# Edge walks: the constant term as block products behind the scan, and another spread of the dense pairs

**Trace summary.** The page is one execution under the profiler, slowest core; times in us unless marked ns, Lnnn a source line. Parts: engine busy times, 40 slices in busy tenths (PEclk is TensorE's granted clock), DMA queues, the critical chain, the costliest instruction groups (busy, mean ns, idle before and its releaser), DMA issues. The chain is left out here.

```text
span 3396.3 us, 47154 instructions
## 1 busy us (share of the span) xinstructions
PE 2598.2 (77%) x11513; PEld 1636.7 (48%) x11513; DVE 2209.7 (65%) x8375; ACT 2001.7 (59%) x4380; POOL 1432.5 (42%) x1505
## 2 busy tenths in 40 slices
PE   5878677787668799999993667888888887775740
PEld 2455445555546645454542224555556555553520
DVE  6656777888977633333346547988888887786630
ACT  1779777767776545555546556666666665553510
POOL 6577665464426400000000006474646464554466
PEclk8889888989888999999995668899999998776875
DMA  4667554555656533333338555554545454333311
GB/s 96 193 194 217 147 162 136 168 168 170 194 171 186 166 118 136 136 136 135 134 120 241 191 194 161 159 159 149 157 151 163 147 160 139 103 105 102 92 57 41
DMA packets 528606, 505.66 MB, mean 149 GB/s; under 512 B 57710, under 2 KB 389589, under 8 KB 528250
## 3 DMA queue, kind: packets, MB, share of 16 engines
q1 hardware_dynamic: 477166, 416.41, 38.4%
q0 software_dynamic: 47184, 85.73, 9.9%
q10 hardware_dynamic: 4028, 0.99, 0.1%
HBM read 247.20 MB, written 260.19 MB: 149 GB/s over the span
## 5 line engine op out<-in xcount | busy, mean ns | idle before, releaser
L1760 POOL DMA_INDIRECT h_G<-step_tab,row_i x294 | 290.9, 990 | 493.9 <-DMA step_tab<-l_NR 255.2
L1760 POOL DMA_INDIRECT h_M<-step_tab,row_i x294 | 280.3, 953 | 198.0 <-PE h_P L1864 99.3
L789 PE MATMUL a_PA<-a_H,w 128*128 128x512 f32 x504 | 278.7, 684 | 92.7 <-ACT a_H L946 89.9
L1509 DVE TENSOR_SCALAR b_Y<-b_BP,col 128x512 f32<-128x512 f32 x148 | 111.1, 751 | 351.3 <-PE b_BP L1463 351.3
L208 ACT ACTIVATE l_ln_sd<-l_ln_mv,lneps 128x8 f32<-128x8 f32 (+1 forms) x136 | 41.0, 301 | 419.5 <-DVE l_ln_mv L2066 372.3
L1491 ACT ACTIVATE b_Z<-b_BQ,bn 128x512 f32<-128x512 f32 x148 | 115.0, 777 | 257.3 <-PE b_BQ L1455 257.0
L1463 PE MATMUL b_BP<-b_Z,w 128*128 128x512 f32 x592 | 266.3, 593 | 0.0
L2102 DVE TENSOR_TENSOR_SCAN h_T<-keep,h_T,h_P 128x512 f32<-128x512 bf16 x196 | 223.3, 1139 | 47.2 <-PE h_P L1864 33.7
L1551 POOL TENSOR_TENSOR b_d<-b_d,neghalf 128x1 f32<-128x1 f32 x1 | 0.6, 573 | 592.2 <-DVE b_d L1542 592.2
L270 POOL DMA_INDIRECT h_G<-msg_tab,row_i x147 | 142.5, 969 | 212.3 <-issue 111.0
L955 ACT ACTIVATE a_H<-a_PA,col 128x512 f32<-128x512 f32 x252 | 161.9, 668 | 88.6 <-PE a_PA L789 88.1
(11 more groups left out here) (355 smaller groups left out, 6702.3 us busy)
## 6 DMA issues: line engine op xcount, KB each, us to landing
b_HI<-hin_tab SPq DMA_DIRECT2D x148, 256.0 KB, 2.8
y_tab<-b_Y SPq DMA_DIRECT2D x148, 256.0 KB, 2.0
l_Y<-y_tab SPq DMA_DIRECT2D x148, 256.0 KB, 3.6
l_X<-x_tab SPq DMA_DIRECT2D x148, 256.0 KB
x_tab<-a_X SPq DMA_DIRECT2D x112, 256.0 KB
hin_tab<-a_HI SPq DMA_DIRECT2D x112, 256.0 KB
a_XR<-in_x SPq DMA_DIRECT2D x97, 256.0 KB, 4.4
out_rows<-l_O SPq DMA_DIRECT2D x97, 256.0 KB, 2.3
```

The source lines that it names most:

```text
L789: nc.tensor.matmul(PA[b][:, 0:nt * P], w[:, :], h[b][:, 0:nt, :].rearrange("p t d -> p (t d)"), start=True, stop=True).then_inc(done, 1)
L1760: pool.indirect_dma_start(out=GR_[i % 2][b][:, k, :], out_offset=None, in_=table[:, :], in_offset=bass.IndirectOffsetOnAxis(ap=row_i[:, t ...
```

**Timings so far.**

- median of three runs: 3402.19 us
- profiled execution: 3398.04 us, span 3396.3 us
- PE, DVE, ACT, POOL busy, share of the span: 77%, 65%, 59%, 42%
- first gather of walks 0, 1 and 2 issued at: 2041.60, 2207.04 and 2372.83 us
- DVE busy in the 50 us from 2450 to 2500: 45.41 us
- PE busy in the same stretch: 44.70 us
- POOL busy in the same stretch: 33.07 us

**Computes.**

```python
# layer 3: h = relu(layernorm(x)); six times, h starting as below
agg = segment_sum(h[src], dst)             # 12,500 edges
message = relu((agg / max(deg, 1)) @ W_h.T + b_h)
h = h + message
x = x + h
# layer 4: a graph convolution with tanh, then a product
h = relu(layernorm(x)); x = x + (tanh(gcn_conv(h, edge_index, W1, b1)) @ W2 + b2)
```

**Patch.** The scan now runs over the gathered rows alone. The constant term is added after it, in the product's PSUM tile: a block product of up to 48 bfloat16 rows. One side (l_LH) holds for each tile the number of incoming edges that the scan has counted so far and the number of those whose source has no incoming edge; the other (l_VB) holds b_h and w times relu(b_h) times W_h, each in three bfloat16 parts, in one block of columns for each tile of a hop. With deg times b_h inside the sum, the affine step is one multiply by 1/deg for each half of a hop. The counts and terms are computed in the first stage, stored, and loaded in the 25 slots at the start (44 small loads, two a slot, behind two memsets of GpSimd). The factor tiles of layer 4 (l_DU) now lie in the memory of l_LH, so their first two loads wait for the last product of walk 5. The order of the slots changes: two lone dense pairs ahead of each of walks 1 to 5 (one ahead of walk 0), no dense pair in the last hop slot of walks 0 to 4, four pairs with hops in walk 5 as before, and four instead of five in the layer 4 walk.

```diff
-            loads = [(w3[:, :], W03[:, :]), (wl[:, :], W0l[:, :]), (whs[:, :], Wh[:, :]), (b3col[:, :], column(b03)),
+            loads = [(w3[:, :], W03[:, :]), (wl[:, :], W0l[:, :]), (whs[:, :], Wh[:, :]), (b3col[:, :], column(b03)), (bhcol[:, :], column(bh)),
...
+            nc.scalar.activation(w3[:, :], ident[:, :], AF.Relu, bias=bhcol[:, :], scale=0.0).then_inc(b3_set, 1)
...
+            nc.tensor.matmul(P3[0][:, 3 * P:4 * P], w3[:, :], wht[:, :], start=True, stop=True)
...
+                nc.vector.tensor_scalar(whs[:, :], P3[0][:, 3 * P:4 * P], e_f[:, 0:1], None, ALU.mult)
...
+            def terms():
+
+                for to, row, rest in ((oh_a, rbh, wl), (oh_b, whs, w3t)):
+                    step(nc.vector.tensor_copy(to[0][:, 0:D], row[:, :]))
+                    step(nc.vector.tensor_tensor(rest[:, :], row[:, :], to[0][:, 0:D], ALU.subtract))
+                    step(nc.vector.tensor_copy(to[1][:, 0:D], rest[:, :]))
+                    step(nc.vector.tensor_tensor(rest[:, :], rest[:, :], to[1][:, 0:D], ALU.subtract))
+                    nc.vector.tensor_copy(to[2][:, 0:D], rest[:, :]).then_inc(terms_set, 1)
+
+            def free_counts(k):
+
+
+                if k == 0:
+                    dve.wait_ge(free_pe, 1)
+                    nc.vector.tensor_tensor_scan(runs[:, 0, :], ef["ef_keep"][:, :], PN[0:NT, 0:P], 0.0, ALU.mult, ALU.add).then_inc(free_dve, 1)
+                elif k == 1:
+                    dve.wait_ge(free_pe, 2)
+                    step(nc.vector.tensor_copy(ends2[:, 0, :], PN[0:2, P:P + NT]))
+                    nc.vector.tensor_tensor_scan(carry2[:, 1:NT + 1], ends2[:, 1, :], ends2[:, 0, :], 0.0, ALU.mult, ALU.add).then_inc(free_dve, 1)
+                elif k == 2:
+                    dve.wait_ge(free_pe, 3)
+                    step(nc.vector.tensor_copy(carry[:, :], PN[0:NT, 2 * P:2 * P + 2]))
+                    step(nc.vector.scalar_tensor_tensor(ef["ef_sw"][:, :], runs[:, 2, :], carry[:, 0:1], runs[:, 0, :], ALU.mult, ALU.add))
+                    nc.vector.tensor_copy(ed["ed_a"][:, :], ef["ef_cn"][:, :])
+                    step(nc.vector.tensor_copy(ed["ed_n"][:, :], ef["ef_sw"][:, :]))
+                    for u, ids in enumerate(("ed_a", "ed_n")):
+                        nc.vector.tensor_scalar(ed["ed_p"][:, :], ed[ids][:, :], 8, 8, ALU.logical_shift_right, ALU.logical_shift_left)
+                        step(nc.vector.tensor_scalar(ed["ed_s"][:, :], ed[ids][:, :], 255, None, ALU.bitwise_and))
+                        nc.vector.tensor_copy(counts[:, 2 * u, :], ed["ed_p"][:, :])
+                        if u == 0:
+                            step(nc.vector.tensor_copy(counts[:, 2 * u + 1, :], ed["ed_s"][:, :]))
+                        else:
+                            nc.vector.tensor_copy(counts[:, 2 * u + 1, :], ed["ed_s"][:, :]).then_inc(free_dve, 1)
...
-    ALONE3, LAST_PAIRS = STEPS - 1, IT // 2 - 3
+    LONE, LAST_PAIRS = 2, IT // 2 - 3
     for w in range(STEPS):
-        if w < ALONE3:
+
+        for _ in range(LONE if w else 1):
             slots.append(Slot3(left.popleft(), ()))
         for i in range(0, IT, 2):
-            with_pair = w < STEPS - 1 or i // 2 < LAST_PAIRS
+            with_pair = i < IT - 2 if w < STEPS - 1 else i // 2 < LAST_PAIRS
...
-    FR = [sb(ctx, f"l_FR{u}", [3 * (STEPS - 1), sum(SUB) * P], BF16) for u in range(2)]
-    DU = [sb(ctx, f"l_DU{u}", [P, sum(SUB) * P]) for u in range(2)]
+
+
+    CR = 24
+    LH = sb(ctx, "l_LH", [P, 2 * IT * P], BF16)
+    VB = sb(ctx, "l_VB", [2 * CR, STEPS, 512], BF16)
+
+    DU = [LH[:, :].bitcast(F32)[:, u * sum(SUB) * P:(u + 1) * sum(SUB) * P] for u in range(2)]
     ZR = [Z, [sb(ctx, f"l_Z{b}", [P, 4, D]) for b in range(2)]]
     ring = lambda n: [[sb(ctx, f"l_{n}{r}{b}", [P, 4, D]) for b in range(2)] for r in range(2)]
     Y, X1, X2, NR = ring("Y"), ring("X1"), ring("X2"), ring("NR")
     HT, O = ([sb(ctx, f"l_{n}{b}", [P, 4, D]) for b in range(2)] for n in ("HT", "O"))
     XB = [[ps(ctx, f"l_XB{r}{b}") for b in range(2)] for r in range(2)]
     PC = [ps(ctx, f"l_PC{b}") for b in range(2)]
+    N_BLOCKS, BLOCKS_A_SLOT = 16 + 4 * sum(SUB), 2
+    assert D0 * BLOCKS_A_SLOT >= N_BLOCKS
...
-            def load_free(i):
-                if IT <= i < F0:
-                    parts, t = 3 * (i // IT), first_tile(i % IT, 0)
-                    after(sp, wk_turn, 2 * (i - 2) + 2 if i >= IT + 2 else 0)
-                    sp.dma_start(FR[i % 2][0:parts, :], free_d[0, t * P:(t + sum(SUB)) * P].partition_broadcast(parts)).then_inc(free_in[i % 2], 16)
-
-                elif F0 <= i < F0 + IT:
+            def block_loads():
+                for typ in range(2):
+                    for k in range(4):
+                        for p in range(2):
+                            r = typ * CR + 6 * k + 3 * p
+                            yield VB[r:r + 3, :, k * P:(k + 1) * P], terms_d[typ, :, :, :]
+                            for b in range(2):
+                                if k < SUB[b]:
+                                    rows = counts_d[2 * typ + p, :, :].rearrange("(i s) e -> i s e", s=sum(SUB))[:, first_tile(0, b) + k, :]
+                                    yield LH[r:r + 3, :].rearrange("r (i h e) -> r i h e", h=2, e=P)[:, :, b, :], rows.partition_broadcast(3)
+
+            def load_factors(i):
+                if F0 <= i < F0 + IT:
                     t = first_tile(i % IT, 0)
-                    if i >= F0 + 2:
+                    if i < F0 + 2:
+                        sp.wait_ge(wk_prod, 2 * F0)
+                    else:
                         sp.wait_ge(wk_z, 2 * (i - 2) + 2)
-                    sp.dma_start(DU[i % 2][:, :], dinv_d[0, t * P:(t + sum(SUB)) * P].partition_broadcast(P)).then_inc(du_in[i % 2], 16)
+                    sp.dma_start(DU[i % 2], dinv_d[0, t * P:(t + sum(SUB)) * P].partition_broadcast(P)).then_inc(du_in[i % 2], 16)
 
             def hop_store(i):
                 w = i // IT
...
                     sp.wait_ge(pn.normed, 2 * i + b + 1)
                     sp.dma_start(edge_rows(last_tab, RR, t, nt), RS[:, t:t + nt, :]).then_inc(l_st[b], 16)
 
+            blocks = iter(list(block_loads()))
             load_y(0)
             load_x1(0)
             load_y(1)
...
             late = None
             for sl in slots:
                 j = sl.pair
+                if j is not None and j < D0:
+                    for to, rows in itertools.islice(blocks, BLOCKS_A_SLOT):
+                        sp.wait_ge(blocks_zero, 2)
+                        sp.dma_start(to, rows).then_inc(blocks_in, 16)
                 if sl.its and sl.its[0] == F0:
                     end_store(IT - 1)
+                    load_factors(F0)
+                    load_factors(F0 + 1)
...
+            nc.gpsimd.memset(LH[:, :], 0.0).then_inc(blocks_zero, 1)
+            nc.gpsimd.memset(VB[:, :, :], 0.0).then_inc(blocks_zero, 1)
...
-                    if IT <= i < F0:
-                        parts = 3 * (i // IT)
-                        at = b * SUB[0] * P
-                        pe.wait_ge(free_in[i % 2], 16 * ((i - IT) // 2 + 1))
-                        nc.tensor.matmul(PH[b][:, 0:nt * P], split_msg[0:parts, :], FR[i % 2][0:parts, at:at + nt * P], start=True, stop=False)
-                        for k in range(nt):
-                            last = nc.tensor.matmul(PH[b][:, k * P:(k + 1) * P], got[:, k, :], ident[:, :], start=False, stop=(k == nt - 1))
-                    else:
-                        for k in range(nt):
-                            last = nc.tensor.transpose(PH[b][:, k * P:(k + 1) * P], got[:, k, :], ident[:, :])
+                    for k in range(nt):
+                        last = nc.tensor.transpose(PH[b][:, k * P:(k + 1) * P], got[:, k, :], ident[:, :])
                     last.then_inc(wk_turn, 1)
...
+                        w, h = i // IT, 2 * (i % IT) + b
+                        rows = CR if w == 0 else 2 * CR
+                        if i == 0:
+                            pe.wait_ge(blocks_in, 16 * N_BLOCKS)
+                        nc.tensor.matmul(PH[b][:, 0:nt * P], LH[0:rows, h * P:(h + 1) * P], VB[0:rows, w, 0:nt * P], start=True, stop=False)
                         for k in range(nt):
-                            last = nc.tensor.matmul(PH[b][:, k * P:(k + 1) * P], T[b][:, k * P:(k + 1) * P], wht[:, :], start=True, stop=True)
+                            last = nc.tensor.matmul(PH[b][:, k * P:(k + 1) * P], T[b][:, k * P:(k + 1) * P], wht[:, :], start=False, stop=(k == nt - 1))
...
                 dve.wait_ge(wk_prod, n + 1)
                 after(dve, wk_out, n - 1)
-                for k in range(nt):
-                    last = nc.vector.scalar_tensor_tensor(Z[b][:, k, :], PH[b][:, k * P:(k + 1) * P], inv_cnt[:, t + k:t + k + 1],
-                                                          rbh[:, :], ALU.mult, ALU.add)
-                last.then_inc(wk_z, 1)
```

(56 more changed lines are left out.)

**Predicted.** VectorE was taken to bound the walks' paired slots: 1.3 us over some 39 slots saves 50 us, less 30 for the order and 3 for set-up, about 17, plus a few from hops without a pair: 3380 us, range 3346 to 3408.

**Effect.** Run time went up by 0.87%.

The changed kernel took 3427.22 us (median of eight, 3423.66 to 3434.07), the kernel before 3397.77 us beside it (eight, 3395.78 to 3404.86). The ratio is 1.0087, with a 95% interval of 1.0075 to 1.0098: slower by 30 us, where 3380 us was forecast, 22 us faster than the kernel before. The profiled execution has a span of 3429.3 us, against 3396.3.

A forecast was written before the change was run, and what follows sets the result against it.

The forecast's parts named there:

- That VectorE sets the pace in a slot with a pair and two hops, and that the affine step saves there: Walks' paired slots: VectorE limits the 21.2 us step; two multiplies for seven instructions save 0.75 us a hop, 1.5 a slot.
- GpSimd was not first: Paired slots of the walks: GpSimd issues fourteen gathers in 21.2 us and idles about 3 us, near the limit, not first.
- the masked product that stood ahead of the scan: Walks: the masked message product, 0.38 us plus weights, leaves the place before the scan, giving up to 0.8 us a slot.
- That the new product behind the scan would take 1.0 us of it back: First hop of a slot: an equal product between scan and products has nothing to hide it, costing about 1.0 us.
- The price of the order: Slot schedule: hop slot without pair 13 us against 19.8, lone pair 13 against 16.6; walks 1 to 4 lose 6 each, net 30.
- That the gathers need hiding at a border: Start of walk 5, without a lone pair before: added lone slots hide a gather wait of about 10 us.
- The remaining terms: Walk 0 gains 7 us, the end stage, one pair lighter, 8; walk 5 loses 30 less a gather wait of about 10.
- Computing the counts: First stage: the set-up of counts and terms adds about 3 us.
- The way to the other side that the prediction named: Slots bound by TensorE-VectorE handover: new product eats the saving, six lone slots unpaid, about 3420 us; slower given 0.16.

**Why the prediction was wrong.**

**The main cause.** The new order of slots made the kernel slower. It moves a dense pair out of the last hop slot of each of walks 0 to 4 into a slot of its own ahead of the next walk, where one lone pair stood already ahead of walks 1 to 4, and one more from layer 4 ahead of walk 5. With the block products kept and five pairs moved back beside the last hops (one lone pair ahead of every walk), the kernel took 3346.74 us, against 3427.22 with the change as it stands: 80 us for five pairs, 16 us each. The other half of the change, the block products with one wide multiply for each half of a hop, pays: with the old order it took 3355.21 us against 3400.42 before. The new order on the old products took 3462.13 us. So the order costs 62 us with the old products and 72 with the new.

**That VectorE sets the pace in a slot with a pair and two hops, and that the affine step saves there.** Right in the main. The forecast was 1.3 us a slot. With the block products and the old order, walks 1 to 4 went from an average of 167.1 us to 157.2, with seven paired slots and one lone each: 1.4 us a paired slot. GpSimd was not first, as the prediction said, though it stood about 4 us a slot (2.95 and 1.06) and not 3. Two multiplies take 1.05 us of VectorE's queue (2185.44 to 2186.02 and 2186.32 to 2186.79, from each one's start to the next start), where seven instructions took 1.8. The Trainium skill, Perfetto Trace Analysis, section "Optimizing Scalar/DVE Operations", puts the access overhead of a VectorE instruction at about 125 ns for PSUM and advises larger operations where the engine is saturated. By it, an estimate, five instructions fewer are worth 0.63 us; the trace has 0.77 us, and agrees in kind.

The rest came as the prediction said it could, from the masked product that stood ahead of the scan. In walks 1 to 4 of the kernel before, VectorE stood 0.72 us at the second scan and 0.18 and 0.61 us at the pair's sums in the slots with both; none of these is left, and a new wait of 0.59 us at the earlier pair's last sum stands against them. The first of them in VectorE's timeline of that kernel:

```profile
2253.28 2.38 DVE L2102 TENSOR_TENSOR_SCAN h_T<-keep,h_T,h_P 128x512 f32<-128x512 bf16 x2 [0.72 <-PE h_P L1864]
```

Walk 0, which never had the masked product, gained less: its second to sixth paired slots went from 20.3 to 19.8 us on average (20.1 to 20.5 before, 19.3 to 20.2 after). The same gain did not come in all of the 39 paired slots over which the prediction summed it, either. In the profiled executions of the kernel before and of that with the block products and the old order, walks 1 to 4 gave 40.0 us, walk 0 gave 3.8 and walk 5 gave 2.5, while layer 4 took 1.9 more and the start 5.3 more, 39 us in all (45 in the medians). Why layer 4 got longer stays open; that its factor load now waits for walk 5's last product was not tried apart.

**That the new product behind the scan would take 1.0 us of it back.** Near. VectorE waits 0.8 to 1.2 us and then 0.44 us in the first hop of most slots with both, 0.2 and 0.44 us in others; before the change, in the paired slots of walks 1 to 4 but the first of each, it did not wait for these products. The two waits are shown in this timeline of VectorE in the changed kernel, with the multiplies of the second hop below them:

```profile
2175.01 0.69 DVE L2184 TENSOR_TENSOR h_Z<-h_P,inv_cnt 128x512 f32<-128x512 f32 x1 [1.02 <-PE h_P L1951]
2176.14 0.56 DVE L2184 TENSOR_TENSOR h_Z<-h_P,inv_cnt 128x384 f32<-128x384 f32 x1 [0.44 <-PE h_P L1951]
...
2185.44 0.66 DVE L2184 TENSOR_TENSOR h_Z<-h_P,inv_cnt 128x512 f32<-128x512 f32 x1
2186.02 0.19 DVE L2158 RECIPROCAL l_ln_rs<-l_ln_sd 128x8 f32<-128x8 f32 x1
...
2186.32 0.55 DVE L2184 TENSOR_TENSOR h_Z<-h_P,inv_cnt 128x384 f32<-128x384 f32 x1
2186.79 1.15 DVE L2205 SCALAR_TENSOR_TENSOR RS<-h_Z,RS 128x512 f32<-128x512 f32 x2
```

The size of the first wait goes with TensorE's granted clock, of which 1.00 is the upper level and 0.5 the lower. In all paired slots of walks 0 to 4 but the first of each walk, in the changed kernel and in that with the old order, VectorE waits under 0.3 us there where the granted clock is 1.00 from the scan to the multiply, and 0.8 to 1.2 us where a stretch at the lower level falls between the two. In the changed kernel the slot from 2261.6 us, with a clock of 1.00, lasts 19.2 us, and that from 2300.7 us, at 0.92 on average, lasts 20.2. In the kernel before, two slots at 1.00 and at 0.92 (from 2309.3 and 2245.7 us) both last 21.2 us. So the change has put TensorE's speed on the path of a paired slot, and the 0.8 to 1.2 us, close to the price that the prediction gave to the product, come only with the lower clock. This is read from the traces and was not tried apart.

**The price of the order. This step failed.** The prediction put the hop slot without a pair at 13 us against 19.8 with one, and a lone slot with no earlier pair's second half at 13 us where one with it takes 16.6, so that a border would cost 6 us more and the order 30 in all. At the border between walks 0 and 1 the hop slot without a pair and the two lone slots measured 17.4, 16.0 and 17.7 us, and the first paired slot behind them 22.7: 73.8 us. With one lone pair and a pair beside the last hops the same work took 20.2, 16.5 and 21.4 us, 58.1 in all. The border costs 15.7 us more, not 6.

The missing 9.5 us, slot by slot: 4.0 are the hop slot's. Taking the pair out saves only 2.8 us (20.2 less 17.4), not 6.8, because what is left is a chain: of 17.4 us VectorE works 10.3, and it stands 4.95 us for products that TensorE issues behind the earlier pair's second half. This is TensorE's timeline in the changed kernel:

```profile
2190.39 3.36 PE L1915 MATMUL l_PC<-l_HT,w 128*128 128x512 f32 x4
2193.68 0.39 PE L1949 MATMUL h_P<-l_VB,l_LH 24*128 24x512 bf16 x1
```

Putting the hop's products first did not help (3431.08 us): 3.58 us of waiting went to that pair's last sum. Another 3.0 us are the first lone slot's, 16.0 where 13 was put, of which about 2.2 are the lower clock's (see below). A pair of its own costs a whole chain: VectorE works 7.8 us of it and TensorE 6.0, waiting in turn for the normalization on ScalarE and the sums on TensorE (5.28 us at 2214.94). The second lone slot takes 1.2 us more than the only one did (17.7 against 16.5), and the first paired slot 1.3 more (22.7 against 21.4), where VectorE stands 3.67 us for the first hop's products and not 2.40, with TensorE's mean clock from the scan to the multiply at 0.56 and not 0.72. Beside two hops the pair's work fills waits that are there anyway.

The order as a whole cost 72 us against the old one with the same products (3427.22 less 3355.21), where 30 were forecast, and outweighed the 45 us that the products save. Of the 72, walks 1 to 4 make 64 where the prediction had 24.

**That the gathers need hiding at a border.** This is where a further lone slot could have paid, and the prediction granted it about 10 us at walk 5, where before there was no lone pair. That size was right: in the kernel before, the first two scans of walk 5 wait 8.66 and 1.92 us for transposed rows. (Of the 34 us that it named beside it some 20 are something else, 0.72 us at a scan in each slot of walks 1 to 4, which the masked product made.) With the block products and the old order VectorE stands 7.00 and 2.33 us for gathered rows there. This is VectorE's timeline of that kernel:

```profile
2836.73 0.64 DVE L202 BATCH_NORM_AGGREGATE l_ln_mv<-l_ln_st 128x2 f32<-128x6 f32 x8 [0.53 <-DVE l_ln_st L193]
2844.37 1.28 DVE L2176 TENSOR_TENSOR_SCAN h_T<-keep,h_T,h_P 128x512 f32<-128x512 bf16 x1 [7.00 <-PE h_P L1936]
2847.98 1.01 DVE L2176 TENSOR_TENSOR_SCAN h_T<-keep,h_T,h_P 128x384 f32<-128x384 bf16 x1 [2.33 <-PE h_P L1936]
```

One lone pair hides all of it: with one ahead of walk 5 too the walk is only 4.2 us longer (204.5 against 200.3), and layer 4, one pair lighter, 13.9 us shorter (169.3 against 183.2). In walks 1 to 4 one lone slot hid it already before the change. A second has nothing left to hide, and GpSimd shows that: at the start of walk 1 in the changed kernel it idles 10.5 and then 8.0 us for TensorE to free the tiles that it filled too early. The first of these waits in its timeline:

```profile
2236.62 0.95 POOL L1836 DMA_INDIRECT h_G<-step_tab,row_i  x1 [10.50 <-PE h_P L1937]
```

**The remaining terms.** They are read from the profiled executions of the changed kernel and of that with the old order, which have the same products. The new order gained 4.0 us in walk 0, where 7 were named, and 13.8 in layer 4, where 8 were; it lost 21.3 in walk 5, where 20 were. Together these lost 3.5 us, where 5 were put. Computing the counts was put at 3 us. Against the kernel before, the first gather of walk 0 came 0.6 us later with the old products, 5.3 us later with the block products in the old order and with one lone pair a walk, 9.7 in the changed kernel, and 14.0 in that with the hop's products put first. The last four have the same instructions in all stages ahead of the walks. So the set-up takes about 5 us, and where the rest comes from in two of these executions the traces do not settle.

**The way to the other side that the prediction named.** It gave 3420 us for the case that the new product eats the whole saving and six further lone slots stand unpaid. The time came near it, for another reason: the products saved 35 to 45 us in either order, and the lone slots cost more than that by themselves.

**The clock.** In the first lone slot TensorE's granted clock averages 0.66, in a slot with a pair and two hops 0.92, where 0.5 is its lower level of 1.2 GHz and 1.00 the upper of 2.4. TensorE had stood 7.7 us before the sums of the lone slot, and their products ran almost wholly at the lower level. The first view below is TensorE's timeline with the first two products of these sums in the lone slot and, behind the dots, in a paired slot of walk 1; the second is the stretch of the lone slot's sums, with the window in us, its length, busy us and number of instructions of PE, PEld, DVE, ACT and POOL, the granted clock, the DMA share and GB/s.

```profile
2212.76 2.08 PE L1900 MATMUL l_XB<-l_NR,ident 128*128 128x512 f32 x2
...
2272.87 1.13 PE L1900 MATMUL l_XB<-l_NR,ident 128*128 128x512 f32 x2
```

```profile
2212.20:2217.40 5.20, 5.17 (x8) 1.66 (x9) 0.69 (x1) 1.51 (x4) 3.90 (x5) 0.51 0.19 50
```

From the first product of these sums to the last, TensorE took 5.2 us. In the kernel with one lone pair ahead of every walk the same products took 3.0 us at a clock of 1.00 (2213.38 to 2216.36). By these two, about 2.2 of the 16.0 us are the clock's, an estimate, which leaves 13.8 for the chain, near the 13 that the prediction gave it. So what the prediction's price of the lone slot lacked is mainly this: here TensorE came to the sums at its lower clock after it had stood. The Trainium skill, TensorE: Matmul & The Clock Gate, section "What's actually happening", says that the clock follows how busy TensorE has been recently; this agrees. No run kept TensorE's clock up in a lone slot, so the share stays an estimate.

**What to carry to other kernels.**

Price a piece of work by where it stands: beside other work it costs what it adds to the engine that limits the slot, alone it costs its whole chain of handovers, and here part of it at TensorE's lower clock. A slot that is emptied keeps the chain of what is left, so the time saved there is read from a slot without the piece and not from the work taken out. Before a wait is padded with work of its own, look whether it is still there, and when a change has two halves, time each alone: here one gained 45 us and the other, on top of it, lost 72.

**What the runs showed of the hardware.**

Two observations were not expected. At a granted clock of 1.00, a bfloat16 product of 48 rows by 512 columns behind the scan took 0.39 us, where one of three to fifteen rows by 512 columns took 0.38 us in the kernel before: the further rows cost nearly nothing. (At the lower level the 48-row product took 0.60 us, which is why a mean over all of them says little.) And a multiply by a broadcast factor, one value for 128 columns, from PSUM took 0.68 us on average for 512 columns, the same as a plain sum of that size, so the broadcast operand cost nothing that shows.
